# Where VectorE adds shared chunks 2 and 3 in an audio tower kernel with a routed FFN

**Profiler page.** The page is one execution under the profiler, slowest core; times in us unless marked ns, Lnnn a source line. Parts: engine busy times, 40 slices in busy tenths (PEclk is TensorE's granted clock), DMA queues, the critical chain, the costliest instruction groups (busy, mean ns, idle before and its releaser), DMA issues.

```text
span 679.5 us, 17965 instructions
## 1 busy us (share of the span) xinstructions
PE 618.5 (91%) x4936; PEld 507.2 (75%) x4937; DVE 331.7 (49%) x1195; ACT 413.6 (61%) x1242; POOL 338.3 (50%) x404
## 2 busy tenths in 40 slices
PE   3769999999998799969999999999999999999897
PEld 1446677777775567757699999999999999998553
DVE  1535768888886344540144444444444444443134
ACT  2749999999997543333455555555555555555553
POOL 1069700237777767886044444444444444444344
PEclk9758999999999799979999999999999999999899
DMA  8990000001111112311222222222222222211896
GB/s 165 333 284 3 2 1 3 13 21 50 46 51 46 49 40 52 88 49 42 51 69 63 68 61 66 62 61 64 63 62 58 63 63 64 63 45 32 194 225 174
DMA packets 53721, 51.10 MB, mean 75 GB/s; under 512 B 11136, under 2 KB 43233, under 8 KB 53617
## 3 DMA queue, kind: packets, MB, share of 16 engines
q1 hardware_dynamic: 42874, 33.20, 20.4%
q0 software_dynamic: 10496, 16.95, 8.5%
q10 hardware_dynamic: 279, 0.07, 0.1%
HBM read 31.28 MB, written 21.00 MB: 77 GB/s over the span
## 4 chain that ended last, share of the span: by engine, by line
PE 70%; ACT 19%; issue 6%; DMA 2%; DVE 2%; SPq 0%; ACTq 0%; POOL 0%; DVEq 0%
PE ps L791 22%; PE ps L780 18%; ACT w_flat L881 9%; PE ps L608 9%; PE ps L595 8%; PE ps L827 3%; PE ps L771 2%; ACT q_t L913 2%; DMA w_flat<-xT 2%; ACT w_flat L889 2%; ACT o_t L920 1%; ACT xt_all L936 1%; PE ps L820 1%; ACT hg_t L911 1%; ACT xlnt L929 1%
## 5 line engine op out<-in xcount | busy, mean ns | idle before, releaser
L963 ACT ACTIVATE hg_t<-ps,w_flat 128x128 f32<-128x128 f32 x544 | 155.0, 368 | 142.1 <-PE ps L780 142.1
L497 POOL DMA_INDIRECT results<-pad_v,xg x136 | 135.0, 993 | 169.3 <-DVE pad_v L1310 166.2
L791 PE MATMUL ps<-w_all,hg_t 128*128 x1088 | 155.4, 286 | 6.2 <-issue 2.9
L472 POOL DMA_INDIRECT ordered<-store,slot_u x128 | 134.9, 1054 | 37.7 <-issue 34.6
L791 PEld LDWEIGHTS ps<-w_all,hg_t 128*128 128x128 f32 x1088 | 131.7, 191 | 23.6 <-issue 18.3
L780 PE MATMUL ps<-w_flat 128*128 128x128 f32 x1088 | 144.2, 276 | 0.8 <-DVE w_flat L1303 0.8
L780 PEld LDWEIGHTS ps<-w_flat 128*128 128x128 f32 x1088 | 132.2, 192 | 1.3 <-DVE w_flat L1303 1.0
L881 ACT ACTIVATE w_flat<-ps,top_s,krec 121x121 f32<-121x121 f32 x256 | 95.8, 486 | 0.3 <-DVE top_s L1139 0.3
L1292 DVE COPY w_flat<-w_all 128x516 f32 x136 | 59.7, 439 | 72.5 <-issue 72.5
L1310 DVE COPY pad_v<-ps 128x128 f32<-128x128 f32 x136 | 39.7, 292 | 92.6 <-PE ps L791 92.4
L608 PEld LDWEIGHTS ps<-w_sb,act_t 128*121 128x121 f32 x512 | 61.7, 196 | 10.3 <-DVE y_all L1226 6.3
(11 more groups left out here) (175 smaller groups left out, 791.9 us busy)
## 6 DMA issues: line engine op xcount, KB each, us to landing
xg<-ordered SPq DMA_DIRECT2D x136, 64.5 KB, 1.9
w_all<-results SPq DMA_DIRECT2D x8, 896.0 KB
w_all<-re_w SPq DMA_DIRECT2D x4, 1024.0 KB, 8.5
w_all<-re_w SPq DMA_DIRECT2D x16, 256.0 KB, 7.3
results<-pad_v,xg POOLq DMA_INDIRECT x136
ordered<-store,slot_u POOLq DMA_INDIRECT x128, 2.5
y<-y_all SPq DMA_DIRECT2D x8, 224.0 KB
w_flat<-xT SPq DMA_DIRECT2D x6, 187.5 KB
```

What stands on the lines that cost most here:

```text
L472: pool.indirect_dma_start(ordered, bass.IndirectOffsetOnAxis(ap=slot_u[:, k, b:b + 1], axis=0), x2_rows[:, b, :], None).then_inc(sorted_in ...
L497: pool.indirect_dma_start(results, bass.IndirectOffsetOnAxis(ap=xg_ids[:, t % U, C:C + 1], axis=0), yg[:, t % R, :], None).then_inc(yg_out ...
L791: mm = nc.tensor.matmul(ps[:, 4 + r % 2, 0:C], hg_t[:, r % 4, fb, :], w_all[:, e, at:at + C], start=(fb == 0), stop=(fb == FB - 1))
L963: g = nc.scalar.activation(hg_t[:, q % 4, fb, :], ps[:, 2 + q % 2, fb * TS:(fb + 1) * TS], ACT.Gelu, bias=w_t[:, q % 4, F + fb:F + fb + 1])
```

**Old kernel.**

| what | value |
|---|---|
| time, median of 3 | 682.12 us (681.29 to 683.16) |
| profiled execution: its own time | 681.37 us |
| profiled execution: span of the trace | 679.5 us |
| mean granted TensorE clock | 0.965 of full speed |
| busy: TensorE matmul | 618.5 us, 91% |
| busy: ScalarE | 413.6 us, 61% |
| busy: GpSimd | 338.3 us, 50% |
| busy: VectorE | 331.7 us, 49% |
| TensorE's share of the chain that ended last | 70% |

**Task.**

```python
x = hidden_states.reshape(-1, h)                       # layer-normalised, 3872 tokens x 128
gate_probs = softmax(x @ gate_w.T)                     # 16 experts
top_v, top_i = top_k(gate_probs, 4)
top_v = softmax(top_v)
combine = einsum('tk,tke->te', top_v, one_hot(top_i, 16))
for e in range(16):
    routed = routed + combine[:, e:e+1] * (gelu(x @ re_w1[e] + re_b1[e]) @ re_w2[e] + re_b2[e])
for j in range(2):
    shared = shared + gelu(x @ se_w1[j] + se_b1[j]) @ se_w2[j] + se_b2[j]
return routed + shared / 2                             # added to h by the caller
```

**Modification.** Two calls of `add_shared` are moved up in VectorE's program, ahead of the first wait for the gate's exponentials. The operations and their operands stay the same.

```diff
             v.tensor_tensor(gate_v[:, :, :], top[:, :, 0:K].rearrange("s b k -> s k b"),
                             top[:, :, 0:1].rearrange("s b k -> s k b").broadcast_to(over_picked),
                             ALU.subtract).then_inc(g_diff, 1)
+            add_shared(2)
+            add_shared(3)
             dve.wait_ge(g_exp, 2)
             then(v.tensor_reduce(zsum[:, :], left[:, :, :], AX.X, ALU.add))
...
             v.tensor_tensor(gate_v[:, :, :], gate_v[:, :, :], first[:, :].unsqueeze(1).broadcast_to(over_picked),
                             ALU.subtract).then_inc(g_diff, 1)
-            add_shared(2)
             dve.wait_ge(g_exp, 3)
...
             for k in range(K):
                 v.tensor_tensor(weighed_pick[:, k, :, :], pick[:, k, :, :],
                                 gate_v[:, k, :].unsqueeze(2).broadcast_to([S, B, E]), ALU.mult).then_inc(weighed, 1)
-            add_shared(3)
             dve.wait_ge(weighed, K)
```

**Estimate beforehand.** TensorE was taken to bound the shared chunks and the tile loop. A gap of 5.45 us plus 2.82 us of low clock, 8.27 us, less perhaps 0.8 us at the tiles' start, left 7.5 us: 674.6 us, range 673.4 to 677.8.

**Outcome.** Faster: a run takes 1.1% less time than it did.

The changed kernel takes 674.26 us (median of 4 runs, 672.42 to 676.33), against 681.70 us of the kernel before beside it (4 runs, 681.12 to 683.16): a ratio of 0.989, with a 95% interval of 0.986 to 0.992. That is 7.4 us less; 674.6 us was predicted.

The account below looks back on a forecast made before the run.

Parts of the forecast that it names:

- The gap, 5.45 us, and the low clock behind it, 2.82 us: TensorE around chunk 4's second products: they follow the first ones at once and run like chunk 5's, saving 8.27 us.
- That the idle time causes the low clock: Chunk 4's second products behind TensorE's gap: 9.95 us where chunk 5 needs 7.13, at clock 0.72; without the gap, saved.
- The start of the tiles, a loss of 0.8 us: Tiles could start at 327.6 us, but the first gathered tile lands at 328.1: 0.5 us back, with start-up perhaps 0.8.
- VectorE's later chain, shorter by two additions: VectorE behind the wait for the gate's exponentials: about 1.3 us leave its chain; no term in the sum.
- That the tiles might be granted less clock: Tile loop, TensorE without a rest: four stretches losing 2.8 us each outweigh the gain, 686 us; chance of slower 0.02.
- The low clock that the range allowed for in another place: At some unnamed place the clock dips all the same: only some 4.7 us of gain remain, 677.4 us.

**Why the prediction was right.**

The prediction was 674.6 us and the measurement 674.26 us. That they agree to 0.3 us is partly luck, since the four runs lie between 672.42 and 676.33 us; the terms of the sum are judged one by one below. The main cause of the 7.4 us is one idle gap on TensorE: its 32 second products of shared chunk 4 (64 instructions) write to the PSUM bank of chunk 2, and VectorE added chunk 2 only after a wait for exponentials that ScalarE computes behind the GELUs of chunk 4. With the addition moved ahead of that wait the gap is gone. Of the change with a wait put back on TensorE alone, VectorE's new order kept, nothing remained: 681.49 us, a ratio of 1.000 to the kernel before.

- **The gap, 5.45 us, and the low clock behind it, 2.82 us.** This sum of 8.27 us was read from the chain of waits of before. In the trace of after the same stretch is 8.28 us shorter: no gap, and the 64 instructions at full speed. Each part was as sized.
- **That the idle time causes the low clock.** The prediction took this from one place in one trace, where the granted clock was 0.72 over the products behind the gap. A gap of 5.21 us made by another wait was followed by 9.72 us for chunk 4's 32 second products, one of 2.90 us by 8.91 us, and without a gap they take 7.29 us. With the gap filled by six other products of TensorE, the same products took 7.25 us. The Trainium skill, in "TensorE: Matmul & The Clock Gate", section "HAM oscillation — how this bites in real kernels", describes this pattern, waits between bursts of matmuls that make the next burst start at half rate; the traces here agree: behind the gap of the kernel before the granted clock was 0.50, the lower of TensorE's two levels, from 298.7 to 303.0 us, and 1.00 again from 305.0 us. One figure holds less well: filling the gap moved the whole time only by 0.8 us, from 681.5 to 680.7, where 2.8 us were expected. In the trace the stretch around the gap is 2.69 us shorter, but 1.1 us are lost again to low clock at the end of the tiles. So the low clock's 2.8 us are shown in the traces, but not by the time of the kernel with the filled gap; why that kernel had less clock later stays open.
- **The start of the tiles, a loss of 0.8 us.** The prediction saw that without the gap TensorE would reach the tiles about when the first gathered tile lands. That came true: TensorE idles 0.24 us ahead of the first tile and waits 0.82 us for the second one's load, which the prediction didn't name, and the way from chunk 4's last product to the first tile's second products is 0.45 us longer than before. The term was right in kind and 0.35 us too large. With the last four scatters delayed by 4.6 us the changed kernel took 681.15 us, so the scatters have no slack left.
- **VectorE's later chain, shorter by two additions.** It was counted for nothing, and it is worth nothing that can be seen: with only chunk 2's addition moved, the kernel took 674.18 us. The four runs would not show a part of 0.6 us.
- **That the tiles might be granted less clock.** This was the way to a slower end. It did not happen; the granted clock was 1.00 from 345 to 600 us in both traces.

The low clock that the range allowed for in another place did not eat up the gain either, though single executions differ by 4 us (672.42 to 676.33 us), and the two profiled ones show only 5.7 us between them, since the execution of after had less clock ahead of the change (0.92 against 0.94 up to the end of chunk 4's first products).

**What to carry to other kernels.**

In the program of an engine that works in order, an operation that frees a buffer for another engine should stand ahead of any wait that it doesn't need itself; here two moved lines, of which one mattered, were worth 1.1%. Price a gap on TensorE as its length plus the slower products behind it, and then look at what was hidden under it: here the first gathered tile had landed 7.8 us before TensorE could use it, and now lands when it is needed, so that the next microsecond has to be found in the scatters as well as on TensorE. Before filling or shortening anything, count the instructions that one product makes: a float32 product was two of them here.

**What the runs showed of the hardware.**

- A gap on TensorE of only 2.90 us was followed by 32 products (64 instructions) that took 8.91 us together in place of 7.29, and one of 5.21 us by 9.72 us for the same products. Nearly twice the gap added only 0.8 us more of slow products.
- With the last scatters delayed, TensorE idled 4.83 us at the start of the tiles. During this gap the clock fell, and from 334.6 to 339.0 us its mean was 0.50, the lower level of 1.2 GHz; there, the four first products of a tile took 1.91 us instead of 1.06.
- A product of 484 columns in float32 is two matmul instructions, 0.81 us together at a granted clock of 1.00 (twelve took 9.74 us in 24 instructions). So is one of 128 columns: 32 of them are 64 instructions and 7.13 us, 0.22 us each.
- Low clock also stood where there were only short waits: at the end of the tiles, behind waits of 0.40 to 0.69 us on VectorE and 0.94 us on ScalarE, the granted clock over 10 us was 0.83 in the kernel before and 0.66 in three of the others, in one trace each.
